# Causal maxima of attention scores: the query split 128 + 69 becomes 69 + 128, and one mask moves into the product

## The chip, the cores and the metric

The kernel runs on all 8 cores of one Trainium2 chip; each core works on 16 of the 128 images and the cores don't talk to each other. The time is that of the slowest core, in device microseconds (us). The kernel before was timed three times: 489.46, 489.66 and 489.91 us, median 489.66.

## The reference, cut to what matters

```python
h = patches(x) @ W + b                       # 196 tokens of 256 features, plus a class token: T = 197
n = layernorm(h)
q = rms(n @ WQ) ; q = [q, q @ WQR]           # 16 heads of 16 features
k = [rms(n @ WK), n @ WKR] ; v = n @ WV
scores = q @ k.T * HD ** -0.5                # 197 x 197 for each head
causal = triu(full(-inf), k=1)               # a query sees no later key
h = h + softmax(scores + causal) @ v @ WO.T
h = h + ffn(layernorm(h))                    # three cycles of a small network
```

The kernel computes the scores twice. A first product, with the queries in the partitions, serves only to find each query's largest allowed score (the *max pass*). A second one, with the keys in the partitions, subtracts that maximum inside the product and feeds the exponential. The change touches the max pass alone.

## The kernel before, in words

All five engines and SyncE's DMA queue run instruction lists written out by hand; semaphores tie them together. In the attention phase, a step `n` runs several images in different stages at once: image `n-1` (called `m`) is in the max pass, image `n-2` (called `o`) in the second product, the exponential and the product with v, image `n` or `n+1` in the projection to q, k and v, and image `n+3` in the embedding. After step 17 comes the feed-forward phase, which the change leaves alone.

Of the 16 heads, four are handled at a time, which makes four rounds `i` = 0 to 3 for each image. A head takes 64 rows of an operand (four blocks of 16: high part, low part and rotated part of q or k; on the k side of the last block the first row is 1, and there the second product picks up the maximum). Two heads share the 128 rows, so a pair `j` has heads `c` = 0 and 1.

A round of the max pass has two parts on TensorE:

- `scores_first` is the part of the first 128 queries, against the first 128 keys. Its moving operand `kZ` holds k of one head, with zeros in the other head's rows, so that all 128 rows can be used: two products of 256 columns, and then one product of the identity with `mask0` (512 columns, bf16), which adds -1e30 above the diagonal. VectorE's `max_first` reduces 128 partitions x 512 values to 4 maxima.
- `scores_halves` is the part of the last 69 queries against all 197 keys (198 with padding): four products of 64 rows, two of which (one head in the upper half of the rows, one in the lower) run side by side. `scores_mask` adds `mask1` to the last 70 columns. VectorE's `max_halves` reduces two banks of 69 x 396.

`kZ` and the second product's `qZ` are filled by DMAs from `kT` and `qT`, on SyncE's queue. In a step the queue's order is: maxima of image `n-2`'s second half of heads, `kZ` (four DMAs), `qZ` (two, once image `n-2`'s second product is through), the next image's patches, maxima of image `n-1`'s first half of heads. TensorE waits for `kZ_loaded[0]` ahead of the first `scores_first` and for `kZ_loaded[1]` ahead of the third. The zeros that stay in `qZ` and `kZ` are written by GpSimd at the start.

At a step's end TensorE transposes the maxima (`mx_transpose`, second half of heads), which needs the last `max_halves` of VectorE; with it the next step begins.

Of the kernel before, what the change touches and what calls it, by code (L numbers as in the profile page):

```python
# [30 lines left out]
P = 128  # L31
# [15 lines left out]
def build(nc, a, slots, out):  # L47
# [14 lines left out]
    with ctx:  # L62
# [35 lines left out]
        mask0 = sb("mask0", [P, 4, P], BF16)  # L98
        mask1 = sb("mask1", [P, 2, E1], BF16)
# [68 lines left out]
        with ExitStack() as first:  # L168
# [16 lines left out]
            kZ = sb0("kZ", [P, 2, H // 2, P], F32R)  # L185
# [56 lines left out]
        s_kz = sem("padded_k_cleared")  # L242
# [44 lines left out]
        kZ_loaded = [sem("k_padded_pairs0_3"), sem("k_padded_pairs4_7")]  # L287
# [72 lines left out]
        N_CP = 20  # L360
# [11 lines left out]
        def _(sp):  # L372
# [13 lines left out]
            sp.wait_ge(s_kz, 1)  # L386

            def pad(dst, src, pairs, s):

                for c in range(2):  # L390
                    rows = slice(c * P // 2, c * P // 2 + P // 2)
                    sp.dma_start(dst[rows, c, pairs, :].bitcast(F32), src[rows, pairs, :].bitcast(F32)).then_inc(s, 16)
# [10 lines left out]
            def step(n, r):  # L403
# [31 lines left out]
        def _(pool):  # L435
# [3 lines left out]
            g.memset(mask0[:], 0.0).then_inc(s_cp, 1)  # L439
# [6 lines left out]
            pool.wait_ge(s_cp, 8)  # L446
# [5 lines left out]
            pool.wait_ge(s_cp, 10)  # L452
# [4 lines left out]
            g.affine_select(out=mask0[:], in_=mask0[:], compare_op=ALU.is_ge, fill=NEG, base=0,  # L457
                            pattern=[[0, 4], [-1, P]], channel_multiplier=1).then_inc(s_cp, 1)
            g.affine_select(out=mask1[:], in_=mask1[:], compare_op=ALU.is_ge, fill=NEG, base=0,
                            pattern=[[0, 2], [-1, E1]], channel_multiplier=1).then_inc(s_cp, 1)  # L460
# [8 lines left out]
            pool.wait_ge(s_cp, 19)  # L469
# [111 lines left out]
            g.memset(qZ[:].bitcast(F32), 0.0)  # L581
            g.memset(kZ[:].bitcast(F32), 0.0).then_inc(s_kz, 1)
# [313 lines left out]
        def _(dve):  # L896
# [23 lines left out]
            dve.wait_ge(s_cp, 15)  # L920
# [107 lines left out]
            def max_first(m, i, k):  # L1028

                dve.wait_ge(s_done, m * 12 + k)  # L1030
                v.tensor_reduce(mx[:, 0, 4 * i:4 * i + 4], ps[:, SBANK[3 * i], :].rearrange("p (a b) -> p a b", b=P),  # L1031
                                AX.X, ALU.max, negate=True).then_inc(s_max, 1)

            def max_halves(m, i, k):

                for c in range(2):
                    dve.wait_ge(s_done, m * 12 + k + c)
                    v.tensor_reduce(mx[:T1, 1, 4 * i + c:4 * i + 4:2],  # L1038
# [936 lines left out]
```

## Time and profile before

| | |
|---|---|
| median of three runs | 489.66 us |
| the profiled execution's own time | 487.97 us |
| its span, slowest core (5) | 486.1 us; the fastest (2) 480.8 us |
| TensorE products busy | 439.6 us, 90% |
| TensorE weight loads busy | 368.6 us, 76% |
| VectorE busy | 369.8 us, 76% |
| ScalarE busy | 325.3 us, 67% |
| GpSimd busy | 275.3 us, 57% |
| `max_first`, VectorE L1031 | 64 reductions, 42.3 us |
| `max_halves`, VectorE L1038 | 128 reductions, 64.7 us |

Busy shares are means over the whole span. The attention phase takes the first 340 us or so; of its steps, eleven in a row (from 56.06 to 271.05 us, counted from one second-half `mx_transpose` to the next) have almost the same length, 19.28 to 19.59 us. The last four are shorter, since no new images come in. A product's recorded start is when TensorE takes it up; its recorded duration includes a fixed way to the end that overlaps the next products. So what products cost is read here from start to start.

### The profile page before, as it was taken

The page shows a single profiled execution, that of the slowest core. Times are in us where ns is not written, and L with a number is a line of the kernel's source. Part 1 is how long each engine was busy: PE and PEld are TensorE (multiplying, and loading weights), DVE is VectorE, ACT ScalarE, POOL GpSimd, SP SyncE. Part 2 cuts the span into 40 slices and gives each one's busy share as a digit, 9 for nine tenths or more (in the row PEclk, how much of TensorE's full clock was granted, in tenths as well). Part 3 has the DMA queues.
Part 4 walks back from the last instruction along what each step waited for, and adds up shares of the span by engine and source line. Part 5 has one row for each costly group of instructions (what it writes and reads, how often), then busy time and mean ns, then how long its engine had stood idle before and what let it go on. Part 6 is the DMA issues. An engine that isn't in the chain of part 4 may idle for free.

```text
span 486.1 us, 11333 instructions; the slowest of 8 cores (480.8 to 486.1 us)
## 1 busy us (share of the span) xinstructions
PE 439.6 (90%) x4016; PEld 368.6 (76%) x4016; DVE 369.8 (76%) x923; ACT 325.3 (67%) x780; POOL 275.3 (57%) x426
## 2 busy tenths in 40 slices
PE   4988899999999999999999999999699979899860
PEld 3987789889898898888988877877588647676430
DVE  6766966979779788797797998596765588269795
ACT  1165778877878788778877977855745665655541
POOL 9446484875957859669668787464572000350043
PEclk9997999999999999999999897899979999999995
DMA  8434252453434524433224225234000000022003
GB/s 223 149 100 106 69 147 48 120 115 93 118 71 111 139 52 120 108 88 80 60 62 105 46 69 113 46 79 103 1 3 1 0 1 0 1 66 69 1 27 108
DMA packets 26721, 36.67 MB, mean 75 GB/s; under 512 B 2264, under 2 KB 22184, under 8 KB 26664
## 3 DMA queue, kind: packets, MB, share of 16 engines
q1 hardware_dynamic: 26664, 35.93, 29.6%
q8 instruction: 33, 0.54, 0.4%
q14 instruction: 24, 0.20, 0.1%
HBM read 11.13 MB, written 3.23 MB: 30 GB/s over the span
## 4 chain that ended last, share of the span: by engine, by line
PE 50%; DVE 21%; ACT 13%; POOL 7%; issue 6%; DMA 2%; SPq 0%; DVEq 0%; POOLq 0%; ACTq 0%
PE ps L1347 13%; PE ps L1757 8%; DVE mx L1038 6%; PE ps L1442 6%; PE ps L1403 5%; PE ps L1773 5%; ACT p L612 4%; DVE hn L966 4%; DVE mx L1031 4%; POOL qkv L512 2%; POOL p L496 2%; POOL qkv L510 2%; DMA w_tok<-in_w_tok 2%; ACT p L616 1%; PE ps L1358 1%
## 5 line engine op out<-in xcount | busy, mean ns | idle before, releaser
L1347 PE MATMUL ps<-xb,w_tok 128*128 128x196 f32 x384 | 84.7, 354 | 2.6 <-DMA xb<-in_x 2.2
L597 POOL TENSOR_SCALAR h<-h,fin 128x256 f32<-128x256 f32 (+1 forms) x28 | 19.6, 712 | 88.0 <-DVE fin L1239 88.0
L1347 PEld LDWEIGHTS ps<-xb,w_tok 128*128 128x128 f32 x384 | 65.0, 199 | 3.3 <-issue 2.4
L1038 DVE TENSOR_REDUCE mx<-ps 69x2 f32<-69x396 f32 x128 | 64.7, 552 | 2.6 <-PE ps L1496 2.5
L612 ACT ACTIVATE p<-ps 128x394 f32<-128x394 f32 x128 | 57.5, 512 | 6.0 <-PE ps L1403 5.0
L496 POOL TENSOR_SCALAR_AFFINE_SELECT p<-p 128x512 f32<-128x512 f32 x64 | 43.8, 685 | 27.4 <-ACT p L612 27.4
L1031 DVE TENSOR_REDUCE mx<-ps 128x4 f32<-128x512 f32 x64 | 42.3, 680 | 21.7 <-PE ps L1489 21.7
L510 POOL TENSOR_TENSOR qkv<-qkv,early 128x256 f32<-128x256 f32 (+1 forms) x32 | 23.1, 722 | 59.2 <-DVE qkv L997 59.2
L1403 PE MATMUL ps<-qZ,kT 128*128 128x396 f32 (+1 forms) x256 | 50.9, 341 | 3.3 <-ACT mxT L605 1.2
L1403 PEld LDWEIGHTS ps<-qZ,kT 128*128 128x128 f32 (+1 forms) x256 | 41.8, 187 | 7.6 <-issue 2.3
L1773 PE MATMUL ps<-a,feed 128*128 128x394 f32 x96 | 37.6, 511 | 5.2 <-ACT a L801 5.0
L605 ACT ACTIVATE qkv<-ps 128x512 f32<-128x512 f32 (+1 forms) x64 | 37.2, 580 | 0.0
L605 ACT ACTIVATE qT<-ps 128x396 fp32r<-128x396 f32 x64 | 28.5, 501 | 10.6 <-PE ps L1442 10.6
L945 DVE TENSOR_SCALAR hT<-ps,early 128x196 f32<-128x196 f32 x32 | 13.2, 414 | 27.5 <-PE ps L1347 27.4
L605 ACT ACTIVATE kT<-ps 128x396 fp32r<-128x396 f32 x64 | 29.8, 493 | 5.5 <-PE ps L1442 5.5
L1442 PE MATMUL ps<-ident_r,k 128*128 128x128 f32 (+1 forms) x256 | 30.3, 254 | 2.3 <-POOL k L518 1.6
L631 ACT ACTIVATE sq<-ps 128x256 f32<-128x256 f32 (+1 forms) x64 | 23.5, 367 | 13.3 <-PE ps L1389 13.3
L1487 PE MATMUL ps<-kZ,qT 128*128 128x256 f32 x128 | 31.8, 345 | 0.1
L1427 PE MATMUL ps<-p,qkv 128*17 128x197 f32 x512 | 30.5, 331 | 0.0
L512 POOL TENSOR_TENSOR qkv<-qkv 128x256 f32<-128x256 f32 (+1 forms) x32 | 28.8, 900 | 2.5
L605 ACT ACTIVATE hnT<-ps 128x512 fp32r<-128x512 f32 (+1 forms) x32 | 15.9, 500 | 21.0 <-PE ps L1377 21.0
L500 POOL TENSOR_SCALAR_AFFINE_SELECT p<-p 69x276 f32<-69x276 f32 x64 | 29.9, 468 | 0.0
(200 smaller groups left out, 1213.8 us busy)
## 6 DMA issues: line engine op xcount, KB each, us to landing
qZ<-qT SPq DMA_DIRECT2D x32, 396.0 KB, 5.1
xb<-in_x SPq DMA_DIRECT2D x16, 588.0 KB, 7.1
kZ<-kT SPq DMA_DIRECT2D x64, 128.0 KB, 2.6
out<-h SPq DMA_DIRECT2D x8, 256.0 KB
out<-h SPq DMA_DIRECT2D x8, 138.0 KB
qZ<-mxT SPq DMA_DIRECT2D x64, 3.1 KB
feed<-in_feed SPq DMA_DIRECT2D x1, 582.5 KB, 11.2
w_tok<-in_w_tok SPq DMA_DIRECT2D x1, 512.0 KB, 7.3
```

Of the source, the lines that this page charges most:

```text
L496: g.affine_select(out=v, in_=v, compare_op=ALU.is_ge, fill=0.0, base=0, pattern=[[0, HG], [1, P]], channel_multiplier=-1).then_inc(m_done, 1)
L510: g.tensor_tensor(k, k, wk, ALU.mult).then_inc(kw_done, 1)
L512: g.tensor_tensor(k, k, qkv[:M, r, t, R, :, 0:HD], ALU.add).then_inc(k_ready, 1)
L605: return s.activation(o, i_, ACT.Copy)
L612: s.activation(p0[:, i, 2 * jj:2 * jj + 2, :], ps[:, (b0, b1)[jj], 0:2 * TE].rearrange("p (a b) -> p a b", b=TE)[:, :, 0:T], ACT.Exp).then ...
L1031: v.tensor_reduce(mx[:, 0, 4 * i:4 * i + 4], ps[:, SBANK[3 * i], :].rearrange("p (a b) -> p a b", b=P), AX.X, ALU.max, negate=True).then_i ...
L1038: v.tensor_reduce(mx[:T1, 1, 4 * i + c:4 * i + 4:2], ps[:T1, SBANK[3 * i + 1 + c], 0:2 * TE].rearrange("p (a b) -> p a b", b=TE), AX.X, AL ...
L1347: mm = t_.matmul(ps[:, W[ft], 0:NP], w_tok[:, k, ft * P:ft * P + P], xb[:, m % XB, k, :], start=k == 0, stop=k == KT - 1)
L1403: mm = t_.matmul(ps[:M, b, x_ * 2 * N:x_ * 2 * N + 2 * N].rearrange("p (a b) -> p a b", b=N), kT[:, par, j, keys], qZ[:, :, j, queries], s ...
L1442: mm = t_.transpose(ps[:, banks[b], j2 * TE + t * P:j2 * TE + t * P + M].bitcast(F32R), x2[:M, t, h:h + 2, :, :].rearrange("p h s d -> p ( ...
L1757: mm = t_.matmul(ps[:, banks[mt], 0:N2], w[:, f, mt * P:mt * P + P], x_[:, c, f, :], start=first, stop=last)
L1773: mm = t_.matmul(ps[:, TB(cyc, G)[e], 0:N2], cn_w2[:, f, :], a1[:, c, f, :], start=f == 0, stop=f == 1)
```

## The change

The 197 queries are split the other way round: the first part now has 69 queries, the second 128. The first part needs only the first 70 keys, and its causal mask is no longer a product of its own. Of the 64 rows of a head only 48 hold data that this pass needs; the other head's 64 rows and the spare 16 are free. New operands `qF` and `kF` (70 columns for each pair and head) hold constant rows there: row `r` of `kF` has -1e30 at one key, and row `r` of `qF` has 1 at the queries before that key and 0 elsewhere. Their product over these rows adds the mask. The second part now runs over 128 queries with 128-column weights, and its mask product covers 128 keys instead of 70.

`kZ` and its four DMAs of 64 rows x 4 x 128 go. In their place come four DMAs of 48 rows x 4 x 70 for `kF` and four for `qF`. The latter wait for `qT`, on the same queue. `F_loaded[0]` and `F_loaded[1]`, which TensorE waits for, now need both operands. At the start, GpSimd no longer clears `kZ` and no longer makes `mask0`; it writes the constant rows with six clears or fills and six selects of 560 values per partition.

```diff
+            def first_rows(dst, src, half):
+                pairs = slice(4 * half, 4 * half + 4)
+                for c in range(2):
+                    rows = slice(c * P // 2, c * P // 2 + 3 * HD)
+                    sp.dma_start(dst[rows, c, pairs, :].bitcast(F32), src[rows, pairs, 0:E1].bitcast(F32))\
+                      .then_inc(F_loaded[half], 16)
...
                     for half in range(2):
                         sp.wait_ge(kT_ready, n * 4 + 2 * half - 2)
-                        pad(kZ, kT[:, par, :, 0:P], slice(4 * half, 4 * half + 4), kZ_loaded[half])
+                        first_rows(kF, kT[:, par], half)
+                    for half in range(2):
+                        sp.wait_ge(qT_ready, n * 4 + 2 * half - 2)
+                        first_rows(qF, qT, half)
                     if there(n - 2):
                         sp.wait_ge(t_done, n * 12 - 12)
-                    else:
-                        sp.wait_ge(qT_ready, n * 4)
-                    pad(qZ, qT, slice(0, H // 2), qZ_loaded)
+                    pad_q()
...
             def max_first(m, i, k):
                 dve.wait_ge(s_done, m * 12 + k)
-                v.tensor_reduce(mx[:, 0, 4 * i:4 * i + 4], ps[:, SBANK[3 * i], :].rearrange("p (a b) -> p a b", b=P),
+                v.tensor_reduce(mx[:T1, 0, 4 * i:4 * i + 4],
+                                ps[:T1, SBANK[3 * i], 0:4 * E1].rearrange("p (a b) -> p a b", b=E1),
                                 AX.X, ALU.max, negate=True).then_inc(s_max, 1)
...
             def scores_first(m, i):
                 b = SBANK[3 * i]
                 bank_free(m, 3 * i)
-                for x_ in range(2):
-                    j = 2 * i + x_
-                    t_.matmul(ps[:, b, x_ * 2 * P:x_ * 2 * P + 2 * P].rearrange("p (a b) -> p a b", b=P),
-                              qT[:, j, 0:P], kZ[:, :, j, :], start=x_ == 0, stop=False)
-                t_.matmul(ps[:, b, :], ident_b[:], mask0[:].rearrange("p a b -> p (a b)"),
-                          start=False, stop=True).then_inc(s_done, 1)
+                for a in range(4):
+                    mm = t_.matmul(ps[:T1, b, a * E1:a * E1 + E1], qF[:, a % 2, 2 * i + a // 2, 0:T1],
+                                   kF[:, a % 2, 2 * i + a // 2, :], start=a == 0, stop=a == 3)
+                mm.then_inc(s_done, 1)
...
             def scores_mask(m, i):
                 for u in (1, 2):
-                    tail = ps[:T1, SBANK[3 * i + u], 0:2 * TE].rearrange("p (a b) -> p a b", b=TE)[:, :, P:TE]
-                    t_.matmul(tail, ident_b[:T1, :T1], mask1[:T1], start=False, stop=True).then_inc(s_done, 1)
+                    tail = ps[:, SBANK[3 * i + u], 0:2 * TE].rearrange("p (a b) -> p a b", b=TE)[:, :, E1:TE]
+                    t_.matmul(tail, ident_b[:], mask1[:], start=False, stop=True).then_inc(s_done, 1)
...
-                        t_.matmul(ps[:T1, SBANK[3 * i + 1 + c], x_ * TE:x_ * TE + TE], qT[rows, j, P:T],
+                        t_.matmul(ps[:, SBANK[3 * i + 1 + c], x_ * TE:x_ * TE + TE], qT[rows, j, T1:T],
                                   kT[rows, par, j, :], start=x_ == 0, stop=False)
```

What this moves on TensorE, in the middle of the program, right behind the second product (`qZ,kT`) of image `o`: before,

```order
L1487 MATMUL ps<-kZ,qT 128x256 [waits k_padded_pairs0_3,hT_ready,kT_ready,qT_ready]
L1487 MATMUL ps<-kZ,qT 128x256
L1489 MATMUL ps<-mask,ident_b 128x512
L1487 MATMUL ps<-kZ,qT 128x256 [waits exp_done]
L1487 MATMUL ps<-kZ,qT 128x256
L1489 MATMUL ps<-mask,ident_b 128x512
L1506 MATMUL ps<-kT,qT 69x198 [waits exp_done,hT_ready]
L1506 MATMUL ps<-kT,qT 69x198 x3
L1506 MATMUL ps<-kT,qT 69x198 [waits exp_done]
L1506 MATMUL ps<-kT,qT 69x198 x3
L1496 MATMUL ps<-mask,ident_b 69x2x70 x4
```

and now, at the same place,

```order
L1508 MATMUL ps<-kF,qF 69x70 [waits first_rows_pairs0_3,hT_ready,kT_ready,qT_ready]
L1508 MATMUL ps<-kF,qF 69x70 x3
L1508 MATMUL ps<-kF,qF 69x70 [waits exp_done]
L1508 MATMUL ps<-kF,qF 69x70 x3
L1526 MATMUL ps<-kT,qT 128x198 [waits exp_done,hT_ready]
L1526 MATMUL ps<-kT,qT 128x198 x3
L1526 MATMUL ps<-kT,qT 128x198 [waits exp_done]
L1526 MATMUL ps<-kT,qT 128x198 x3
L1516 MATMUL ps<-mask,ident_b 128x2x128 x4
```

Three products of a round's first part have become four narrow ones; the order of the parts has stayed. On SyncE's queue, in a step of the middle, before (`qZ<-mxT` are the rows of maxima, `xb` the next patches),

```order
L392 DMA kZ<-kT 64x4x128 [waits kT_ready]
L392 DMA kZ<-kT 64x4x128
L392 DMA kZ<-kT 64x4x128 [waits kT_ready]
L392 DMA kZ<-kT 64x4x128
L392 DMA qZ<-qT 64x1584 [waits scoresT_done]
L392 DMA qZ<-qT 64x1584
```

and now

```order
L399 DMA kF<-kT 48x4x70 [waits kT_ready]
L399 DMA kF<-kT 48x4x70
L399 DMA kF<-kT 48x4x70 [waits kT_ready]
L399 DMA kF<-kT 48x4x70
L399 DMA qF<-qT 48x4x70 [waits qT_ready]
L399 DMA qF<-qT 48x4x70
L399 DMA qF<-qT 48x4x70 [waits qT_ready]
L399 DMA qF<-qT 48x4x70
L392 DMA qZ<-qT 64x1584 [waits scoresT_done]
L392 DMA qZ<-qT 64x1584
```

Four issues have come in between the last for k and the first for `qZ`.

## Rows read from the trace of the kernel before

**Rows 1.** Chain that ended last, in order of time, one step: start us, us, what

```profile
212.33 0.34 PE ps L1366 x2
...
220.85 0.89 ACT p L612 x2
...
227.16 0.68 DVE mx L1031
227.83 1.51 DVE hn L966 x2
...
230.29 0.60 DVE mx L1031
230.89 0.96 DVE mx L1038 x2
```

**Rows 2.** Busy time by stretch: us, PE, PEld, DVE, ACT, POOL, clock, DMA share, GB/s

```profile
212.33:231.90 19.57, 19.34 (x213) 17.11 (x213) 16.17 (x41) 15.79 (x42) 14.14 (x23) 1.00 0.32 71
```

**Rows 3.** Timeline of PE: start us, us, what [idle before it, who ended it]

```profile
231.90 0.34 PE L1366 MATMUL ps<-ident,mx 128*8 128x128 f32 x2 [0.23 <-DVE mx L1038]
```

**Rows 4.** Groups by form, DVE: count | busy us, mean ns | idle before, releaser

```profile
L1038 DVE TENSOR_REDUCE mx<-ps 69x2 f32<-69x396 f32 x128 | 64.7, 552 | 2.6 <-PE ps L1496 2.5
L1031 DVE TENSOR_REDUCE mx<-ps 128x4 f32<-128x512 f32 x64 | 42.3, 680 | 21.7 <-PE ps L1489 21.7
...
L973 DVE TENSOR_REDUCE ss<-sq 69x32 f32<-69x512 f32 x16 | 10.7, 669 | 0.7 <-ACT sq L631 0.7
```

**Rows 5.** Timeline of PE, first two rounds of a max pass

```profile
221.51 0.44 PE L1487 MATMUL ps<-kZ,qT 128*128 128x256 f32 x2
...
222.26 0.39 PE L1489 MATMUL ps<-mask,ident_b 128*128 128x512 bf16 x1
222.58 0.59 PE L1506 MATMUL ps<-kT,qT 64*69 64x198 f32 x8
223.10 0.43 PE L1496 MATMUL ps<-mask,ident_b 69*69 69x140 bf16 x4
223.34 0.82 PE L1377 MATMUL ps<-ident_r,hnS 128*128 128x128 f32 x8
```

**Rows 6.** Groups by form, PE

```profile
L1506 PE MATMUL ps<-kT,qT 64*69 64x198 f32 x256 | 22.5, 274 | 0.7 <-DVE mx L1038 0.7
L1403 PE MATMUL ps<-qZ,kT 128*69 128x140 f32 x128 | 20.8, 248 | 0.0
```

**Rows 7.** Groups by form, PE's weight loads

```profile
L1487 PEld LDWEIGHTS ps<-kZ,qT 128*128 128x128 f32 x128 | 22.0, 202 | 1.3 <-issue 0.3
...
L1506 PEld LDWEIGHTS ps<-kT,qT 64*69 64x69 f32 x256 | 12.7, 137 | 10.2 <-issue 7.5 <-DVE mx L1038 0.5 <-DVE mx L1031 0.3
```

**Rows 8.** Timeline of SyncE's queue: a middle step, then the last two

```profile
233.85 2.77 SPq L392 DMA_DIRECT2D kZ<-kT  x4
241.28 1.12 SPq L392 DMA_DIRECT2D qZ<-qT  x2
...
310.40 2.66 SPq L392 DMA_DIRECT2D kZ<-kT  x4
315.33 1.11 SPq L392 DMA_DIRECT2D qZ<-qT  x2
...
326.15 2.97 SPq L392 DMA_DIRECT2D kZ<-kT  x4
330.75 1.11 SPq L392 DMA_DIRECT2D qZ<-qT  x2
```

**Rows 9.** DMA issues: count, KB each, median us from issue to landing

```profile
kZ<-kT SPq DMA_DIRECT2D x64, 128.0 KB, 2.6
```

**Rows 10.** Timeline of POOL, start of the program

```profile
3.10 0.63 POOL L457 TENSOR_SCALAR_AFFINE_SELECT mask<-mask 128x512 bf16<-128x512 bf16 x1
...
11.13 1.80 POOL L582 MEMSET kZ<- 128x2048 f32 x1
17.72 0.25 POOL L480 TENSOR_SCALAR ve<-mv 128x2 f32<-128x2 f32 x1 [4.79 <-DVE mv L957]
```

More of the change, by code:

```diff
@@ L96, in build @@
         ident_r = sb("ident_r", [P, P], F32R)
-        mask0 = sb("mask0", [P, 4, P], BF16)
-        mask1 = sb("mask1", [P, 2, E1], BF16)
+        mask1 = sb("mask1", [P, 2, P], BF16)
         rms_eps = sb("rms_eps", [P, 1])
@@ L184, in build @@
             qZ = sb0("qZ", [P, 2, H // 2, TE], F32R)
[L185 removed]
+            qF = sb0("qF", [P, 2, H // 2, E1], F32R)
+            kF = sb0("kF", [P, 2, H // 2, E1], F32R)
             mxT = sb0("mxT", [H // 2, 2, T], F32R)
@@ L359, in build @@
         N_CV = 20
-        N_CP = 20
+        N_CP = 18
         def images(eng, step):
@@ L385, in _, with pad_q @@
             sp.wait_ge(s_cp, N_CP)
-            sp.wait_ge(s_kz, 1)
-            def pad(dst, src, pairs, s):
+            sp.wait_ge(s_kz, 13)
+            def pad_q():
                 for c in range(2):
                     rows = slice(c * P // 2, c * P // 2 + P // 2)
-                    sp.dma_start(dst[rows, c, pairs, :].bitcast(F32), src[rows, pairs, :].bitcast(F32)).then_inc(s, 16)
+                    sp.dma_start(qZ[rows, c, :, :].bitcast(F32), qT[rows, :, :].bitcast(F32)).then_inc(qZ_loaded, 16)
+            def first_rows(dst, src, half):
[4 more added lines that the diff above has]
+                      .then_inc(F_loaded[half], 16)
             def max_rows(m, half):
@@ L456, in _ @@
                             pattern=[[-1, P]], channel_multiplier=1).then_inc(s_cp, 1)
[L457 to L460, printed above, removed]
+            g.affine_select(out=mask1[:], in_=mask1[:], compare_op=ALU.is_gt, fill=NEG, base=0,
+                            pattern=[[0, 2], [-1, P]], channel_multiplier=1).then_inc(s_cp, 1)
             g.affine_select(out=sign[:], in_=sign[:], compare_op=ALU.is_ge, fill=-1.0, base=P // 2 - 1,
@@ L579, in step, with mask_rows @@
                     norm2((n - 6) // 2)
-            g.memset(qZ[:].bitcast(F32), 0.0)
-            g.memset(kZ[:].bitcast(F32), 0.0).then_inc(s_kz, 1)
+            g.memset(qZ[:].bitcast(F32), 0.0).then_inc(s_kz, 1)
+            def mask_rows(k_, q_, rows, at, done):
+                k_, q_ = k_[rows], q_[rows]
+                g.memset(k_.bitcast(F32), 0.0).then_inc(s_kz, 1)
+                g.memset(q_.bitcast(F32), 1.0).then_inc(s_kz, 1)
+                pool.wait_ge(s_kz, done)
+                g.affine_select(out=k_, in_=k_.bitcast(F32), compare_op=ALU.not_equal, fill=NEG, base=at + 1,
+                                pattern=[[0, H // 2], [-1, E1]], channel_multiplier=1).then_inc(s_kz, 1)
+                g.affine_select(out=q_, in_=q_.bitcast(F32), compare_op=ALU.is_ge, fill=0.0, base=at,
+                                pattern=[[0, H // 2], [-1, E1]], channel_multiplier=1).then_inc(s_kz, 1)
+            mask_rows(kF[:, 0], qF[:, 0], slice(0, P), -3 * HD, 3)
+            mask_rows(kF[:, 1], qF[:, 1], slice(0, P), -3 * HD, 7)
+            pool.wait_ge(s_kz, 9)
+            mask_rows(kF[:, 1], qF[:, 1], slice(0, P // 2), 0, 11)
             pool.wait_ge(s_cv, N_CV)
@@ L1362, in mx_transpose @@
             def mx_transpose(m, half):
-                for t in range(2):
-                    M = TS[t]
-                    mm = t_.transpose(ps[:H // 2, MB(m)[half], t * P:t * P + M],
-                                      mx[:M, t, half * H // 2:half * H // 2 + H // 2], ident[:M, :M])
+                for part, (at, M) in enumerate(((0, T1), (T1, P))):
+                    mm = t_.transpose(ps[:H // 2, MB(m)[half], at:at + M],
+                                      mx[:M, part, half * H // 2:half * H // 2 + H // 2], ident[:M, :M])
                 mm.then_inc(mx_transposed, 1)
```

25 lines of the change are left out of this document (12 added, 13 removed).

## The prediction, made before the changed kernel ran

> **What bounds the kernel now.** I read the comparison of the cores first (the spans differ by 5 us, with the mean granted clock; no core stands apart for another reason), then the chain in order of time over one step, then the stretch table, the timeline of each engine in that step, the groups by form, and last SyncE's queue, since the change adds DMAs there.
>
> The chain runs once through every engine in a step [rows 1]: TensorE from the maxima's transpose at 212.33 to the second product, ScalarE's exponentials from 220.85, GpSimd's selects and k's weights, then VectorE until 231.85: the cast of k, the third `max_first` (0.68), two `hn` (1.51), `max_halves`, the fourth `max_first` (0.60), `max_halves` (0.96), and TensorE again. The first two `max_first` of an image lie ahead of the cast that waits for GpSimd, so only two of four are on the chain. Beside it, TensorE is a second bound: it is busy 19.34 of 19.57 us [rows 2], and the one idle stretch is the 0.23 us before the maxima's transpose, which waits for VectorE [rows 3]. A step can get shorter only as far as both get shorter.
>
> **VectorE.** `max_first` reads 280 values instead of 512. 512 take 680 ns and 396 take 552 [rows 4]: 128 ns for 116 values, 1.10 ns each; 512 values in 69 partitions take 669 ns, so the count of partitions isn't in it. 232 fewer save 0.25 us; two on the chain are **0.50 us per step**. `max_halves` reads the same 396 values in 128 partitions instead of 69: nothing, for the same reason.
>
> **TensorE, narrow products.** Two rounds of `scores_first` now take 222.58 - 221.51 = 1.07 us from start to start [rows 5]. In it is one change from 128-row to 64-row tiles: the last mask product starts at 222.26, its 512 columns take 0.21 at 2.4 GHz, and the next product starts 0.11 later than that. The change stays, so two rounds are 0.96 us, an image's four 1.93. Now there are 16 products of 70 columns with 69-column weights. The nearest row is the mask's four of 140 columns, also with 69-column weights: 0.24 us, 60 ns each [rows 5]. The columns alone would be 31 ns (0.45 ns each, from 26 ns for 58 columns, [rows 6]); a whole recorded weight load with nothing hidden is 137 ns [rows 7]. Weights are loaded beside the running product, so the load and not the 70 columns sets the pace; I take 65 ns, near the 60. Sixteen are 1.04 us: **0.89 us less**; at 60 ns 0.97 less, at 137 ns 0.26 more.
>
> **TensorE, second part.** Weights have 128 columns instead of 69: 202 against 137 ns recorded, 65 ns more [rows 7]. There are eight pairs in an image, each pair loading side by side; in rows 5, four pairs take 0.52 us with one tile change of 0.11 in it, 0.10 a pair, of which 198 columns are 0.09. So the longer load is hidden in part. Between 0 and 8 x 65 = 0.52; I take the middle, **0.28 more**. The eight mask products grow from 140 to 256 columns: 116 x 0.42 ns = 49 ns each, **0.39 more**; nothing hides that, as 60 ns for 140 columns is column time already.
>
> TensorE's sum: 0.89 - 0.28 - 0.39 = 0.22 us less per image (ends: 0.58 less, 1.17 more). With the 0.23 us of idle time that goes, it can shorten a step by 0.45; VectorE allows 0.50. The step follows the smaller: **0.45 us**. What is late next is TensorE itself.
>
> **SyncE's queue and landings.** One step's four `kZ` issues take 2.77 us, 0.69 each, and end at 236.62; `qZ` is issued at 241.28, when the second product is through, which is also when TensorE takes up the scores [rows 8]. So the cover is 4.66 us. `kF` takes `kZ`'s place at the same moments; the four `qF` issues stand behind it. The last one needed for the first round starts 0.69 us after `kF`'s last issue ends and lands 2.6 us later, if it behaves as `kZ` [rows 9]: 3.29 us, hidden with 1.4 us to spare. The four issues end before 241.28 too, so `qZ` isn't moved. What if that cover is gone? In the steps at the end TensorE has no embedding to do and gets to the scores sooner: the cover is 315.33 - 313.06 = 2.27 us and 330.75 - 329.12 = 1.63 us [rows 8]. There the scores start 1.0 and 1.7 us late, and everything behind them in TensorE's order (products with v, projection) with them. The two steps ahead of those lie between 2.27 and 4.66; I take 0.4 us of delay each. Together 3.5 us. Against it, these four steps save VectorE's 0.50 to 1.00 us each (in them VectorE starts its maxima only when the scores are there, so the first two count in part): 3.0. Net **0.5 us lost** over the end; without any compensation 3.5, with none of the delays 3.0 gained. The first step loses its gain to the same late landing: nothing.
>
> The Trainium skill speaks against the pieces that the new DMAs move. A piece was 128 x 4 = 512 bytes and becomes 70 x 4 = 280. Its page DMA: Bandwidth & Descriptors, section Specifications, gives 512 bytes as the least for full rate, with read-modify-write below. No row of before shows these transfers with pieces under 512 bytes, so the trace neither agrees nor disagrees. By that rule landing would grow; what it would do here is the third rival.
>
> **GpSimd at the start.** 560 values in a select: 0.63 us for 512 gives 0.69; a clear: 1.80 us for 2048 gives 0.49 [rows 10]. Six of each are 7.1 us. Gone: 1.80 for `kZ`, about 1.1 for `mask0`. The clears ended at 12.93, now at about 17.5 to 18 with the waits between; the first real work there starts at 17.72 and now waits 4.79 us for VectorE [rows 10]. Nothing to 0.3 us; I take nothing.
>
> **The sum.** Eleven like steps x 0.45 = 5.0 us, less 0.5 at the end: 4.5. From the profiled execution's 487.97 (span 486.1) that is 483.5; the median lies 1.69 above the profiled time: **485.2 us**.
>
> **Rivals.**
>
> 1. *Narrow products cost 80 ns, not 65* (the weight load isn't hidden so well). 1.28 us for 16, TensorE saves -0.02, a step gains 0.2: 2.2 - 0.5 = 1.7 us, 488.0. For it: half of the recorded 137 ns lies in no product's shadow here, since a product of 70 columns is short. Against: the mask's 60 ns with weights just as wide, though of bf16.
> 2. *Slower: narrow f32 products run at a quarter of the speed.* 4 x 31 = 125 ns, 2.0 us for 16; TensorE gains -0.07, loses 0.28 and 0.39, gets back 0.23: a step is 0.51 longer, 5.6 + 0.5 us, 495.8. It decides from 93 ns a product on. Against it: 198 and 140 columns differ by 26 ns [rows 6], which is one column per 2.4 GHz cycle, at 140 as well; whether 70 falls out of this, no row shows.
> 3. *Slower: pieces of 280 bytes land late in every step.* The cover holds up to 4.66 - 0.69 = 3.97 us of landing. At twice 2.6 us, 5.2, TensorE would stand 1.2 us in each step: 19.34 - 0.22 + 1.2 = 20.3, 0.75 x 11 = 8 us, and over 5 at the end, some 503. Against: fewer pieces (192 instead of 256), fewer bytes, and 2.6 us for 128 KB is mostly not the data's time, as the four follow each other by 0.69.
> 4. *The full 0.50 in all 16 steps*, with the late landings swallowed by slack that I don't see: 8 us, 481.7.
> 5. *No change*: the end costs its 3.5 us and a step gains 0.3: 489.8.
>
> **How the numbers follow.** Forecast 0.47; rival 1 0.20; rival 2 0.06; rival 3 0.05; rival 4 0.15; rival 5 0.07. Faster by over 0.2% (1 us, about what a measurement here can tell): forecast, 1 and 4: 0.82. Within 0.2%: 0.07. Slower: 0.11. The range leaves out the two slower rivals and the tail beyond rival 4: 481.2 to 490.2.
>
> **What would show it.** In the changed profile: `max_first` at about 430 ns; the eleven steps at 19.1 us; TensorE's idle time before the maxima's transpose gone; two rounds' first part in 0.5 to 0.65 us with its tile change; `qF` landing ahead of the scores in the middle, and TensorE waiting for it 1 to 2 us in the last two steps. Wrong would be: narrow products at 80 ns or over from start to start, a wait for `qF` in the middle, or a step that stays at 19.57 while both engines have less to do, which would mean a third chain.

## The result and the profile after

The changed kernel takes 491.79 us (median of 20 runs), the kernel before 489.52 in the same comparison. The ratio is 1.0045, with a 95% interval from 1.0028 to 1.0063: slightly slower. Forecast were 485.2 us and a range from 481.2 to 490.2; the result lies outside it, on the slow side. Medians here are over all runs, while ratios leave out those that were slow at a lower clock: two of these 20, one of e2's five and one of e3's four (495.45 us without it).

The spans of the cores, first of after, with the mean granted clock. Each core's place is random to some microseconds (in the kernel before they lie between 480.8 and 486.1), and the time is that of the slowest:

```profile
core 2: 489.2 us, clock 0.957
core 3: 482.1 us, clock 0.974
core 4: 490.7 us, clock 0.961
core 7: 482.5 us, clock 0.972
```

So I cut every core's span at the maxima's transposes of the second half of heads, which begin a step, and took medians over the eight cores. Each stretch is read from TensorE's timeline; "idle" is TensorE's idle time ahead of `scores_first` in the last four steps.

| us | up to the first cut | eleven steps | last four steps | rest | one middle step | idle |
|---|---|---|---|---|---|---|
| before | 55.5 | 215.0 | 66.7 | 146.7 | 19.57 | 0.1 |
| after | 57.1 | 212.1 | 70.2 | 146.9 | 19.24 | 4.1 |

The middle steps did get shorter, by 0.33 us each. What that saved went back at the end of the attention phase. Four groups and two DMA issues of after's page (line, engine, operation, out<-in, count | busy us, mean ns | idle before and what ended most of it; for the issues KB each and median us to landing):

```profile
L1061 DVE TENSOR_REDUCE mx<-ps 128x2 f32<-128x396 f32 x128 | 64.9, 556 | 10.1 <-PE ps L1516 10.0
...
L1053 DVE TENSOR_REDUCE mx<-ps 69x4 f32<-69x280 f32 x64 | 26.8, 437 | 23.1 <-PE ps L1508 23.1
...
L1508 PE MATMUL ps<-kF,qF 128*69 128x70 f32 x256 | 27.3, 241 | 7.8 <-DMA qF<-qT 7.8
...
kF<-kT SPq DMA_DIRECT2D x64, 52.5 KB, 2.2
qF<-qT SPq DMA_DIRECT2D x64, 52.5 KB, 2.1
```

`max_first` (L1053) takes 437 ns, `max_halves` (L1061) 556, as it did with 69 partitions [rows 4]. The padded rows land in 2.1 to 2.2 us, sooner than `kZ` did [rows 9]: the third rival is dead. But TensorE stands 7.8 us in all waiting for `qF`. Most of that is at the end; the chain of one middle step looks so (start us, us, what):

```profile
215.67 0.34 PE ps L1388 x2
...
230.51 0.43 DVE mx L1053
230.94 1.69 DVE hn L988 x2
232.63 0.48 DVE mx L1061
```

Beside [rows 1], `max_first` fell from 0.68 to 0.43, and `hn` rose from 1.51 to 1.69. TensorE is now busy 19.12 us of the step from 215.67 (a stretch as in [rows 2]):

```profile
215.67:234.95 19.28, 19.12 (x217) 17.47 (x217) 16.19 (x41) 15.72 (x41) 14.12 (x23) 1.00 0.30 68
```

### The profile page after: what moved, and what is told of

Read it like the earlier page. It is cut to its first block, busy times and chain, and to the rows that moved or that the text cites. A ratio compares the mean times of both kernels' runs of the same rounds, so it can differ in the third digit from the quotient of the medians.

```text
span 490.7 us, 11536 instructions; the slowest of 8 cores (482.1 to 490.7 us)
## 1 busy us (share of the span) xinstructions
PE 436.1 (89%) x4080; PEld 373.7 (76%) x4080; DVE 361.0 (74%) x923; ACT 323.9 (66%) x780; POOL 280.8 (57%) x435
## 4 chain that ended last, share of the span: by engine, by line
PE 61%; ACT 12%; DVE 11%; POOL 4%; issue 4%; DMA 3%; SPq 3%; DVEq 0%; POOLq 0%; ACTq 0%
PE ps L1370 13%; PE ps L1777 8%; PE ps L1464 5%; PE ps L1793 5%; PE ps L1411 5%; PE ps L1425 4%; PE ps L1526 3%; PE ps L1449 3%; DVE mx L1061 3%; ACT p L634 3%; PE ps L1508 2%; PE ps L1516 2%; SPq L399 2%; DVE hn L988 2%; DMA w_tok<-in_w_tok 2%
## 5 line engine op out<-in xcount | busy, mean ns | idle before, releaser
L1061 DVE TENSOR_REDUCE mx<-ps 128x2 f32<-128x396 f32 x128 | 64.9, 556 | 10.1 <-PE ps L1516 10.0
L1370 PEld LDWEIGHTS ps<-xb,w_tok 128*128 128x128 f32 x384 | 65.1, 199 | 3.7 <-issue 2.6
L1425 PE MATMUL ps<-qZ,kT 128*128 128x396 f32 (+1 forms) x256 | 48.2, 322 | 4.3 <-ACT qT L627 1.4
L1425 PEld LDWEIGHTS ps<-qZ,kT 128*128 128x128 f32 (+1 forms) x256 | 38.3, 170 | 9.5 <-issue 3.3
L1053 DVE TENSOR_REDUCE mx<-ps 69x4 f32<-69x280 f32 x64 | 26.8, 437 | 23.1 <-PE ps L1508 23.1
L1030 DVE CAST k<-qkv 128x512 fp32r<-128x512 f32 (+1 forms) x32 | 29.9, 934 | 12.1 <-POOL qkv L518 12.1
L1508 PE MATMUL ps<-kF,qF 128*69 128x70 f32 x256 | 27.3, 241 | 7.8 <-DMA qF<-qT 7.8
L1411 PE MATMUL ps<-w_high,hnT 128*128 128x256 f32 (+1 forms) x128 | 29.4, 311 | 3.8 <-ACT hnT L627 1.9
L1449 PE MATMUL ps<-p,qkv 128*17 128x197 f32 x512 | 31.5, 339 | 0.9 <-POOL p L506 0.9
## 6 DMA issues: line engine op xcount, KB each, us to landing
kF<-kT SPq DMA_DIRECT2D x64, 52.5 KB, 2.2
qF<-qT SPq DMA_DIRECT2D x64, 52.5 KB, 2.1
```

Source lines behind the costliest of these rows:

```text
L1061: v.tensor_reduce(mx[:, 1, 4 * i + c:4 * i + 4:2], ps[:, SBANK[3 * i + 1 + c], 0:2 * TE].rearrange("p (a b) -> p a b", b=TE), AX.X, ALU.ma ...
L1370: mm = t_.matmul(ps[:, W[ft], 0:NP], w_tok[:, k, ft * P:ft * P + P], xb[:, m % XB, k, :], start=k == 0, stop=k == KT - 1)
L1411: mm = t_.matmul(bank[:, f], hnT[:, 2 * f + g, t * P:t * P + M], w[:].rearrange("p s h d -> p s (h d)"), start=w is w_high, stop=w is w_low)
L1425: mm = t_.matmul(ps[:M, b, x_ * 2 * N:x_ * 2 * N + 2 * N].rearrange("p (a b) -> p a b", b=N), kT[:, par, j, keys], qZ[:, :, j, queries], s ...
L1449: t_.matmul(ps[SLOT * i:SLOT * i + HD + 1, W[jj], j2 * T:j2 * T + T], qkv[:, r, 0, V, 4 * j + i, :], p0[:, j, i, :], start=True, stop=Fals ...
L1508: mm = t_.matmul(ps[:T1, b, a * E1:a * E1 + E1], qF[:, a % 2, 2 * i + a // 2, 0:T1], kF[:, a % 2, 2 * i + a // 2, :], start=a == 0, stop=a ...
```

## Experiments at the ends of the attention phase

In the last four steps the four `qF` issues start only when `kF`'s are through, and little is left of the time that hid them in the middle. SyncE's queue on core 4, and TensorE when it gets to the scores (start us, us, engine, line, operation, [idle before <- what ended it]):

```profile
294.31 2.65 SPq L399 DMA_DIRECT2D kF<-kT  x4
297.00 3.36 SPq L399 DMA_DIRECT2D qF<-qT  x4
300.40 1.24 SPq L392 DMA_DIRECT2D qZ<-qT  x2
...
300.70 0.66 PE L1508 MATMUL ps<-kF,qF 128*69 128x70 f32 x8 [1.91 <-DMA qF<-qT]
```

Theory A: this late landing is the whole difference between a faster and a slower kernel. Its rival, called theory B in the first expectations: VectorE and TensorE gained less than thought, and the waits only stand where there was slack. Four kernels tell them apart.

**e1_order**: in the first and the last four steps the first half of `qF` is issued ahead of the second half of `kF`.

```diff
+if n == 1 or n > B - 4:
+    for half in range(2):
+        sp.wait_ge(kT_ready, ...); first_rows(kF, kT[:, par], half)
+        sp.wait_ge(qT_ready, ...); first_rows(qF, qT, half)
```

> The changed kernel with one thing moved on SyncE's queue: in the first step and the last four, the order is kF half 0, qF half 0, kF half 1, qF half 1, so that the first round's operands are landed after four issues instead of six. Theory A (late landing): the change's loss sits at the two ends, where TensorE waits for qF (1 to 2 us in each of the last steps, 2.7 us in the first); here these waits fall below 0.5 us each, the middle steps stay at 19.25 us, and the time falls by 3 to 5 us from 491.8, to 487 to 489 (0.994 to 0.998 of before). Theory B (the loss is TensorE's own, from the wider second part; the waits only stand where TensorE would have waited for VectorE later): the time stays at 490.5 to 492.

Measured: 487.79 us, ratio 0.9954 [0.9928, 0.998]. The last four steps take 65.5 us, the idle time ahead of `scores_first` in them is 1.7. One reordered list of issues turns the change from slower into faster.

**e2_no_qF**: no `qF` DMAs; the first part's weights come from `qT` itself, and the padded rows of `kF` are zero, so the first part has no causal mask.

```diff
-for half in range(2):
-    sp.wait_ge(qT_ready, ...); first_rows(qF, qT, half)
+sp.wait_ge(qT_ready, n * 4)
-qF[:, a % 2, 2 * i + a // 2, 0:T1]
+qT[:, 2 * i + a // 2, 0:T1]
```

> The changed kernel without qF: the narrow products take their weights straight from qT, and the constant rows of kF are zero, so the first part's maxima are taken without the mask. Four DMAs per step fewer, and the scores wait for kF alone. It prices the whole of qF's landing. Theory A: no wait for operands at either end, middle steps at 19.25 us as in the changed kernel, 485 to 487 us (0.990 to 0.994 of before). Theory B: 490 to 492 us.

Measured: 485.37 us, ratio 0.9911 [0.9881, 0.9941]; last four steps 65.1 us, idle 0.6.

**e3_before_more_dma**: the kernel before, with four more DMAs like `qF`'s in each step into a tile that nobody reads, which the scores wait for.

```diff
+for half in range(2):
+    sp.wait_ge(qT_ready, ...)
+    for c in range(2):
+        sp.dma_start(qX[rows, pairs, :], qT[rows, pairs, 0:E1]).then_inc(kZ_loaded[half], 16)
```

> The kernel before with four more DMAs per step, those of qF, into a spare tile, at the place where the change has them, and with the scores waiting for them too; nothing else is changed. Theory A: middle steps stay at 19.57 us, the first step and the last four get 0.5 to 2 us longer each, 493 to 496 us (1.007 to 1.013 of before). Theory B: within 1 us of before.

Measured: 496.31 us, ratio 1.0106 [1.0054, 1.0158]. The middle step stays at 19.56; the last four steps go from 66.7 to 70.4, with 4.2 us idle. What TensorE waits for there, on core 5 (engine, line, waited for: us in total, times, longest):

```profile
PE ps L1493 <- DMA qX<-qT: 3.4, 3, 1.5
```

So the added DMAs cost nothing in the middle and some 3.7 us at the end, with no other part of the change present. Of the 1.06% (5.2 us) the rest lies in the first stretch (57.6 against 55.5 us), where the DMAs were added too; between kernels that are alike there, it scatters by about 1 us.

**e4_before_short_max**: the kernel before, `max_first` reading 70 of each 128 keys; the other 58 are left out of the maximum.

```diff
-ps[:, SBANK[3 * i], :].rearrange("p (a b) -> p a b", b=P)
+ps[:, SBANK[3 * i], :].rearrange("p (a b) -> p a b", b=P)[:, :, 0:E1]
```

> The kernel before with one thing changed: max_first reads the first 70 of each head's 128 keys (280 values instead of 512), so the maxima of the first part leave out keys 70 to 127. It is VectorE's part of the change alone. If TensorE is the next bound, a middle step shortens by its idle time of 0.23 us only, to 19.34, and the run is 486 to 487 us (0.993 to 0.995). If VectorE alone bounds the step, it shortens by 0.3 to 0.5 us and the run is 483 to 485 us. If neither, nothing changes.

Measured: 485.41 us, ratio 0.9912 [0.9891, 0.9933]; middle step 19.28, eleven steps 212.0, last four 65.5. VectorE's part alone gives 0.29 of the 0.33 us per step, and there the chain of a step is TensorE's alone (its longest pieces between 212 and 252 us hold no VectorE row): 19.28 is what TensorE's old work takes with nobody to wait for. At the end the shorter `max_first` is worth 66.7 - 65.5 = 1.2 us.

Theory A holds: with the landing gone, the end is 70.2 - 65.1 = 5.0 us shorter (e2), with the issues reordered 4.7 (e1).

That is more than TensorE waits: its idle time ahead of `scores_first` is 4.1 us in after and 0.6 in e2. The cores of after say where the rest comes from. These are the last four steps on cores 3 and 5 (columns as in [rows 2], the clock is the third number from the right):

```profile
269.19:335.66 66.47, 58.12 (x705) 48.73 (x705) 49.53 (x119) 49.13 (x131) 45.75 (x71) 0.97 0.34 77
```

```profile
268.95:342.97 74.02, 65.77 (x705) 54.63 (x706) 49.29 (x119) 49.06 (x131) 45.72 (x71) 0.84 0.31 70
```

Both have 4.0 us of that idle time. On cores 3, 6 and 7 the four steps take 66.4 to 67.1 us at a mean granted clock of 0.95 to 0.97; on the other five, with 4.0 to 5.1 us idle, 70.0 to 74.0 us at 0.84 to 0.93. So the waits by themselves cost 1.3 to 1.9 us against e2, and up to 7 us more go with stretches at 1.2 GHz instead of 2.4. On the five, the clock fell in the last step 0.4 to 2.1 us after TensorE's wait for `qF` (1.5 to 2.6 us long) had ended; on the three it stayed up there, after waits of 1.4 to 1.6 us. No run sets the clock apart from the waits, but the middle steps point the same way: there TensorE hardly waits, and in all thirteen traces its clock fell on four cores only, each time 0.6 to 1.8 us behind a stop of 1.5 to 2.3 us (the stops of a section below). Nine other stops, of 1.0 to 1.6 us, had no fall behind them. The clock falls in before's last four steps too (0.87 to 0.97), without waits for operands; they take 66.2 to 67.7 us there.

## Experiments on the middle step

Why 0.33 and not 0.45? Both engines had to be looked at. The timeline of VectorE and GpSimd in a step of before (core 5) first:

```profile
227.76 1.58 DVE L966 TENSOR_SCALAR hn<-h,mv,rstd 128x256 f32<-128x256 f32 x2
...
226.87 1.63 POOL L525 TENSOR_TENSOR q<-qkv,q 128x256 fp32r<-128x256 f32 x2
```

and of after (core 4):

```profile
230.87 1.76 DVE L988 TENSOR_SCALAR hn<-h,mv,rstd 128x256 f32<-128x256 f32 x2
...
230.21 1.58 POOL L531 TENSOR_TENSOR q<-qkv,q 128x256 fp32r<-128x256 f32 x2
```

GpSimd's `q_low_part` ends at 228.50 in before and 231.79 in after; the first `hn` ends 0.15 us behind it in both. It starts 0.18 us earlier against it now and takes 1.06 us instead of 0.89. Theory B: VectorE gives 0.17 of its 0.50 back there. Rival C: TensorE is the bound.

**e7_half_max**: e1, `max_first` reading 35 of each 70 keys; the other keys are left out of the maximum.

```diff
-...rearrange("p (a b) -> p a b", b=E1)
+...rearrange("p (a b) -> p a b", b=E1)[:, :, 0:E1 // 2]
```

> The issue order of e1, and `max_first` reads 35 of each 70 keys (the other 35 are left out of the maximum); TensorE's work is unchanged. 140 values fewer at 1.1 ns are 0.15 us, twice per step on the chain. Theory B (VectorE still bounds the step): the step goes from 19.24 to TensorE's own 19.1 us or just below, and the idle time before the maxima's transpose goes from 0.05 to 0. Rival C (TensorE bounds it): the step stays at 19.24 within 0.02.

Measured: the step is 19.11 us (486.65 in one run). So VectorE had still been a bound in e1, and rival C falls. Now TensorE is: the chain of a step on core 2 holds no VectorE row. Of 0.30 us saved ahead of and behind `hn` 0.13 arrived, and the first `hn` grew once more, by 0.15; the longest of the 32 (ns min/median/max, before, after, e7 and e10 in turn, each its own trace):

```profile
L966 DVE TENSOR_SCALAR hn<-h,mv,rstd x32: 397/772/906, 19.5 to 286.5; 128x256 f32<-128x256 f32 x16, 69x256 f32<-69x256 f32 x16
```

```profile
L988 DVE TENSOR_SCALAR hn<-h,mv,rstd x32: 403/772/1070, 20.9 to 288.9; 128x256 f32<-128x256 f32 x16, 69x256 f32<-69x256 f32 x16
```

```profile
L995 DVE TENSOR_SCALAR hn<-h,mv,rstd x32: 403/772/1216, 19.9 to 281.4; 128x256 f32<-128x256 f32 x16, 69x256 f32<-69x256 f32 x16
```

```profile
L996 DVE TENSOR_SCALAR hn<-h,mv,rstd x32: 399/816/1277, 20.9 to 286.7; 128x256 f32<-128x256 f32 x16, 69x256 f32<-69x256 f32 x16
```

What VectorE gained ahead of `hn`, 0.25 us in after and 0.40 in e7, `hn` gave back all but 0.08: it ends when GpSimd lets it. In the eight steps looked at on all eight cores of before, e4, after and e7, the first `hn` ended 0.15 us behind the end of a GpSimd operation each time, and in e4, where nothing but `max_first` is shorter, it is 1.06 us long as well.

**e5_hn_later**: e1, with the two `hn` behind `max_halves`.

```diff
+max_halves(n - 1, 2, 8)
 hn_apply(n + 2, 0)
 hn_apply(n + 2, 1)
-max_halves(n - 1, 2, 8)
```

> The issue order of e1, and VectorE's two `hn` moved from ahead of the third image part's `max_halves` to behind them. In the changed kernel the first `hn` takes 1.06 us instead of 0.89 since it now starts 0.25 us earlier, into GpSimd's `q_low_part` (230.21 to 231.79). Theory B (the overlap with GpSimd took 0.17 of VectorE's 0.50): behind the two `max_halves` the first `hn` is back at 0.89 us or less, VectorE's chain from the cast of k to the last `max_halves` is 0.17 shorter, and a middle step goes from 19.24 to about 19.1 us, where TensorE is the bound; 1.5 to 2 us less than e1. Rival C (TensorE alone bounds the step now, VectorE has slack): the step stays at 19.24 or gets longer, since `hn` and with it TensorE's transposes of hn come 0.96 us later; then within 0.2% of e1 or up to 1% slower.

Measured: 493.48 us, ratio 1.0088 [1.0061, 1.0115]; the step is 19.89 us, the opposite of theory B; only rival C had allowed for a longer one. `hn` behaved as theory B says (the first is 0.84 to 0.89 in most steps), but theory B had overlooked what `hn` covers. VectorE's timeline in a step of e5:

```profile
229.46 0.43 DVE L1060 TENSOR_REDUCE mx<-ps 69x4 f32<-69x280 f32 x1
230.38 1.05 DVE L1068 TENSOR_REDUCE mx<-ps 128x2 f32<-128x396 f32 x2 [0.50 <-PE ps L1524]
231.35 1.60 DVE L995 TENSOR_SCALAR hn<-h,mv,rstd 128x256 f32<-128x256 f32 x2
```

`max_halves` waits 0.50 us for the mask product, which TensorE reaches only behind the projection. In the other kernels `hn` fills that wait. Its place is good; only its length is GpSimd's.

**e10_short_qlow**: e1, and `q_low_part` of the second token tile does 2 of 16 heads; the low parts of the other 14 stay zero.

```diff
+hs = slice(0, 2) if t else slice(0, H)
-g.tensor_tensor(q2[:M, t, :, 1, :], ...)
+g.tensor_tensor(q2[:M, t, hs, 1, :], ...)
```

> The issue order of e1, and GpSimd's `q_low_part` for the second part of the tokens computes 2 of 16 heads (the low parts of the other 14 heads of these queries stay zero). Theory B2 (VectorE's first `hn` can't work beside GpSimd's `q_low_part`; it ends 0.15 us after that ends, however early it starts, so VectorE's gain ahead of it is swallowed): `q_low_part` there takes 0.1 to 0.2 instead of 0.68 us, the first `hn` takes 0.5 to 0.8 instead of 1.06, and the step falls from 19.24 to TensorE's 19.11. Rival (the length of `hn` has another cause, its operands or TensorE): `hn` stays at 1.06 and the step at 19.24.

Measured: the opposite of both expectations. The step is 19.50 us (489.69 in one run), `hn` 1.26 and 0.81. VectorE, GpSimd and TensorE in one step of core 2:

```profile
227.47 2.00 DVE L996 TENSOR_SCALAR hn<-h,mv,rstd 128x256 f32<-128x256 f32 x2
...
226.82 1.12 POOL L539 TENSOR_TENSOR q<-qkv,q 128x256 fp32r<-128x256 f32 x2
227.90 0.68 POOL L531 TENSOR_TENSOR k<-qkv,k 69x256 fp32r<-69x256 f32 x1
...
231.79 0.34 PE L1396 MATMUL ps<-ident,mx 69*8 69x69 f32 x2 [0.26 <-DVE mx L1069]
```

The shortened operation ends too early: `hn` isn't through by then, and goes on to the end of GpSimd's next one (`k_low_part`, 228.58), plus the same 0.15 us. The first `hn` became 0.21 us longer and the second 0.04, the step 0.26, with nothing added to VectorE or TensorE. That `hn`'s length, set by GpSimd, moves the step is shown by this; that it ends behind GpSimd's *first* operation is what I had wrong. Which of GpSimd's operations lets it pass isn't known beyond that: in the cases seen `hn` went on past those that ended up to 0.5 us after it had begun, and ended with the next, 0.7 to 1.1 us after.

The Trainium skill, page SBUF — State Buffer, section "SBUF: two separate sides", says that VectorE (in some of its modes, or with two inputs from SBUF) and GpSimd share a port pair under an exclusive lock, and that the one that comes second is blocked until the other's instruction is done. The trace agrees in that `hn` ends 0.15 us behind a GpSimd instruction; it doesn't show which mode `hn` runs in, and in e10 the end of an instruction beside it, twice, was not enough to let it pass.

**e6_half_weights** and **e11_before_wide** are about TensorE. Two rounds of `scores_halves` were to cost more by their 128-column weights. In after:

```profile
224.83 0.73 PE L1508 MATMUL ps<-kF,qF 128*69 128x70 f32 x8
225.48 0.86 PE L1526 MATMUL ps<-kT,qT 64*128 64x198 f32 x8
226.28 0.39 PE L1516 MATMUL ps<-mask,ident_b 128*128 128x256 bf16 x2
```

The first part takes 225.48 - 224.83 = 0.65 us for two rounds, against 1.07 [rows 5]; over an image the three stretches of first part fell by 0.96. The second takes 0.80, against 0.52; its three stretches rose from 1.24 to 1.77 (0.10 of it idle), 0.53 us more, not 0.28. Pairs follow each other by 0.17 to 0.20 us instead of 0.09 to 0.15.

e6 is e1 with 69-column weights in the second part (queries 138 to 196 get no maximum of their own); its mask product and `max_halves` have 69 partitions too, which the cut doesn't show:

```diff
-t_.matmul(ps[:, SBANK[...], ...], qT[rows, j, T1:T], ...)
+t_.matmul(ps[:T1, SBANK[...], ...], qT[rows, j, T1:T1 + T1], ...)
```

> The issue order of e1, and the second part's products with 69-column weights instead of 128 (queries 138 to 196 get no maximum of their own; the mask of the second part in 69 rows too, `max_halves` in 69 partitions). The columns that stream by stay the same. Theory D (the load of 128-column weights into 64-row tiles isn't hidden, and it sets the pace of the pairs): pairs follow each other by about 90 to 100 ns instead of 195, the second part of an image takes 0.4 to 0.5 us less on TensorE, and TensorE stands idle that much longer before the maxima's transpose, as VectorE bounds the step; the step shortens by 0.1 at most. Rival E (the pairs wait for something else, the bank or the narrow products ahead): the pairs stay at 195 ns.

e11 is the kernel before with 128-column weights there (queries 69 to 196; 69 rows are still reduced, so the maxima belong to other queries), and in its mask product:

```diff
-t_.matmul(ps[:T1, SBANK[...], ...], qT[rows, j, P:T], ...)
+t_.matmul(ps[:, SBANK[...], ...], qT[rows, j, T1:T], ...)
```

> The kernel before, with only the second part's weights widened from 69 to 128 columns (queries 69 to 196; `max_halves` still reads 69 rows, so the maxima belong to other queries) and the mask's weights with them; the first part stays as before. Theory D2 (the wide weights alone make the second part slow): the pairs follow by 0.19 us throughout and the image's three stretches of the second part grow from 1.24 to about 1.75 us, the step by the same 0.5. Rival H (the wide weights cost 0.05 per pair, and the rest of the changed kernel's 0.53 comes from the run of short products ahead of them, which TensorE passes faster than its instructions follow): first to second pair 0.19, the pairs after it about 0.13 to 0.15, together 0.25 to 0.35 us per image, and the step longer by as much.

Measured (488.29 and 489.81 us, one run each), first e6's two rounds (core 3), then e11's (core 0):

```profile
218.06 0.79 PE L1534 MATMUL ps<-kT,qT 64*69 64x198 f32 x8
218.78 0.30 PE L1524 MATMUL ps<-mask,ident_b 128*69 128x256 bf16 x1
```

```profile
223.19 0.69 PE L1506 MATMUL ps<-kT,qT 64*128 64x198 f32 x8
223.81 0.42 PE L1496 MATMUL ps<-mask,ident_b 69*128 69x140 bf16 x4
```

Two rounds: 0.72 us in e6, 0.62 in e11. Over the image, e11 adds 0.19 us to before (1.43 against 1.24) and e6, whose weights are the old ones, adds 0.22 (1.46, an idle 0.19 in it left out). So wide weights alone are 0.19, less than my 0.28; the run of short products ahead leaves a cost on what follows it, 0.22 (0.20 of it in the first stretch, behind eight of them). Together they are 0.41 of 0.43 us; the other 0.10 of the 0.53 is the idle time, which the profile puts down to ScalarE's `mxT`. Theory D (weights alone, both parts) falls, rival H is nearer, though its 0.25 to 0.35 was too much for e11. Why the products behind the short ones are slow, whether by the pace of TensorE's instructions or otherwise, isn't settled. e11's step stayed at 19.58: the 0.23 us of idle time took the 0.19 in. I had written that the step would grow, and shouldn't have. In e6 too the step stays, at 19.24, and the idle time before the maxima's transpose takes what TensorE saved:

```profile
228.14 0.34 PE L1396 MATMUL ps<-ident,mx 69*8 69x69 f32 x2 [0.36 <-DVE mx L1069]
```

## Experiments on a stop that was not there before

On six of eight cores one middle step of after is 0.6 to 1.1 us longer than the rest, that of image 6. TensorE on core 3, in the middle of the projection, waits for nothing that the profile shows:

```profile
166.96 0.38 PE L1411 MATMUL ps<-w_high,hnT 128*128 128x256 f32 x1
168.35 0.38 PE L1411 MATMUL ps<-w_high,hnT 128*128 128x256 f32 x1 [1.01 <-issue]
```

It is the 1558th product of the records: on 6 cores of after, 7 of e1 and 3 of e2, for 0.46 to 2.31 us, never in before. (Two cores of after also stop at the 707th, for 0.30 and 0.84 us, and all eight of e7 at the 2652nd, for 0.24 to 0.81.) The stop of 2.31 us made its step 3.8 us longer, as the clock fell behind it. What goes with it is one 16 KB instruction transfer on a DMA queue of its own. In after it begins 9.6 and 10.4 us into the step on cores 0 and 7, which don't stop, and 12.7 to 13.3 us into it on the six that do; in e2 at 14.2 on the core that stops for 2.31 us. Late alone is not enough: in before, e4 and e11 the transfer of this step begins 12.7 to 14.8 us into it on 3, 7 and 8 cores, and TensorE, whose program is a different one there, doesn't stop. The DMA view (packets, MB, share) of core 0 from 162.4 to 163.0 us, ahead of `xb`'s data, and of core 3 from 165.7 to 166.9, in the thick of `qZ` and `xb` data:

```profile
q8 instruction: 1, 0.02, 12.6%
```

```profile
q1 hardware_dynamic: 52, 0.26, 93.8%
q8 instruction: 1, 0.02, 5.1%
```

**e8_shift**: e1, with twenty small products more at the start of TensorE's program.

```diff
+for _ in range(20):
+    t_.matmul(ps[:HD, 0, 0:HD], wdq[:], wuqT[:], start=True, stop=True)
```

> The issue order of e1, and twenty more small products on TensorE at the start of the program, ahead of everything (they take under 2 us, before the first image's work). In the changed kernel and in e1 TensorE stands still 0.46 to 1.5 us on most cores at one and the same instruction, the 1558th product of the records (in the projection of image 6), where nothing in the profile releases it. Theory F (TensorE's instructions arrive late there, the fetch of 16 KB being held up behind the 396 KB of `qZ` and the 588 KB of `xb`): the stop comes about twenty products earlier in that step, in `scores_halves`, or it goes, since the fetch falls elsewhere. Rival G (something of image 6's data or of the DMA queue): the stop stays before the same product of the projection.

Measured: the eleven steps take 211.4 to 211.8 us on all eight cores (485.12 us in one run). The stop of image 6 is gone; what is left is 0.22 us on three cores, at the 952nd product, in image 3's projection.

**e9_shift_timed**: the same kernel, timed.

> The kernel of e8 (the issue order of e1 and twenty small products at the start of TensorE's program), timed. In e8's profile no core stops in the middle steps and the eleven steps take 211.6 us as a median of the cores, against 212.3 in e1, whose slowest cores lose 0.7 to 1.5. Theory F (the stops went with the shift, and cost the slowest core 0.5 to 1 us): 487.0 us or less where before takes 489.7, a ratio of 0.994 or below. Rival G (the stops were a matter of the single run): the stops are back, and the time is that of e1, 0.9954.

Measured: 486.11 us, ratio 0.9947 [0.9929, 0.9966]. The stop of image 6 is gone on all cores again, so it hangs on where TensorE's instructions lie in its program and not on image 6's data. But six cores now stop at the 952nd product, four for 0.2 us, one for 0.8 and the slowest core for 1.8:

```profile
113.88 0.28 PE L1418 MATMUL ps<-w_low,hnT 128*128 128x256 f32 x1 [1.79 <-issue]
```

So the shift removes one stop and not the cause, and e9 can't be told from e1 (their intervals overlap). That the instructions come late behind the large transfers fits this and is what I think; it is not shown, as no run took the large transfers away. The Trainium skill, page Runtime: NRT & Kernel Launch, section "Instruction fetch mechanics", says that instructions are fetched in blocks of 16 KB by a queue of the engine's own, at a cost that is mostly hidden. The trace agrees on the size and the queue; if the stops are the fetch's, the cost is not hidden here, up to 2.31 us at one block.

## Why the prediction was wrong, step by step

Medians of the cores: forecast -4.5 us, measured 484.5 to 486.8, +2.3. The difference of 6.8 lies in three places, the eleven steps, the last four and the first.

- **Eleven steps: forecast -5.0, measured -2.9.** A step gained 0.33, not 0.45, for 0.12 x 11 = 1.3 us; the stops took 0.7 (212.1 against 211.4 on core 0, which has none); the rest is that the first of the eleven has other work and gained 0.2. The step of the prediction that failed here is "VectorE, 0.50 us per step". The 0.25 per `max_first` is right (0.68 to 0.43), but I took `hn`'s length for fixed, though [rows 1] show it right behind. By e7 and e10 it is GpSimd that ends it: 0.17 of the 0.50 went into a longer `hn` (0.89 to 1.06).
- **TensorE: forecast -0.22 per image.** TensorE alone went from 19.28 (e4) to 19.11 (e7), -0.17. The sum came out near, its terms less so: narrow products 0.96 less (0.89 forecast; 62 to 63 ns each, 65 forecast), masks 0.34 more (0.39), wide weights 0.19 more (0.28), and two terms that were missing, the products behind the short ones, 0.24 more, and a wait of 0.10. These add to -0.09; of 0.08 I can't say where it lies. Rivals 1 and 2 are dead. "What is late next is TensorE itself" is half wrong: both still wait for each other a little.
- **Last four steps: forecast +0.5, measured +3.5.** The delays were forecast as 0.4, 0.4, 1.0 and 1.7, 3.5 us together; idle for `qF` are 4.1 as a median, so the late landing was sized well. Two steps of the sum failed. The first is the compensation of 3.0: without the DMAs the four steps gain 1.6 (e2), by VectorE alone 1.2 (e4). I noted that VectorE can start there only when the scores are there, and then still took 3.0. The second is a term that I had at nothing, TensorE's clock: on five cores the four steps spent more time at 1.2 GHz and took 4.9 to 8.9 us more than e2's, on the three where the clock held only 1.3 to 1.9 more. On those three the end came close to the forecast (66.4 to 67.1 us, 66.7 in before), but by luck: the gain and the price of the waits were both taken too large.
- **First step: forecast 0, measured +1.6**, of which TensorE's idle time for `qF` is 1.7 as a median (2.7 on core 4). e1 is back at 55.6 us, but the median of this stretch lies from 55.5 to 56.7 in e1 and the kernels built on it, which are alike in it, so half of it may be chance. I gave the loss of a gain here and not a loss.
- **GpSimd's start: forecast nothing.** Its first real work still waits for VectorE, 1.0 us instead of 4.8 [rows 10], so this was right.
- **Landing of 280-byte pieces.** The prediction cited the Trainium skill's page DMA: Bandwidth & Descriptors, section Specifications, against them. The trace doesn't bear it out here: 2.1 to 2.2 us for 52.5 KB, 2.6 for the 128 KB of `kZ`, and a piece of 280 bytes kept a DMA engine busy for 19 ns as a median, one of 512 for 38. What counted was the number of issues ahead of it on one queue, as e1 shows, which moves nothing else.

The nearest rival was the fifth (a step gains 0.3, the end costs 3.5), which I gave 0.07. Both of its numbers came true, the second by other parts than it names, and the first step and the stops made it slower still. The chances were wrong, I think, because each of the small losses was rated alone, each as covered by slack, while the time adds them.

The version with the first halves of both operands issued first (e1, 0.9954, or with the shift, 0.9947) is about 0.5% faster than the kernel before, and by that some 0.9% faster than the changed kernel.

## What to carry to other kernels

- A DMA added to a queue is hidden where the consumer is busy with other work and bare where a pipeline fills and drains. Work out the landing for the last steps as carefully as for the middle, and order the issues by who needs them first: that alone was worth 0.9% here. A wait can cost more than its length: look at the granted clock of the stretch behind it, core by core.
- Time saved ahead of an instruction that another engine ends is not saved. Before counting a gain along a chain, ask of each instruction behind it whether its length depends on what runs beside it; in the trace, compare its end, not its duration, with the neighbour's end.
- A filler in a wait has a place for a reason: look at what the instruction behind it waits for before moving it.

## What the runs showed of the hardware that I had not expected

- One `tensor_scalar` of 128x256 f32 on VectorE took 0.40 us in the first and last steps and 0.89, 1.06, 1.21 or 1.26 us in the middle ones of before, after, e7 and e10, by where GpSimd's operations lay beside it; there it ended 0.15 us behind the end of one of them.
- Shortening a GpSimd operation by 0.44 us (0.68 to 0.24) made the step 0.26 us longer (e10).
- Products of 70 columns with 69-column weights follow each other by 62 to 63 ns, but the 64-row products behind a run of them take 0.22 us more per image even with narrow weights (e6).
- TensorE stopped for 0.5 to 2.3 us in the middle of a run of products, with nothing that the profile shows to wait for, at a place that twenty more instructions at the start moved away. That it waited for its instructions is likely and not shown.
- With 3.8 to 5.1 us of waits, the last four steps of the attention phase took 66.4 to 67.1 us on the cores whose clock held (0.95 to 0.97) and 70.0 to 74.0 on those where it fell (0.84 to 0.93).
